# A ternary gated FFN with its two hidden products in three PSUM banks, its second layer three steps behind, and its second normalisation folded into the quantisation scale

### What is the reference?

```python
x = _layernorm(x + _L1_attn_ref(x, Wq, Wk, Wv, Wo, gamma, beta))
x = _layernorm(x + _L1_xattn_ref(16, 128, 512, w, u, x, ctx_2048))   # a WKV recurrence
x = _layernorm(x + _L1_ffn_ref(x, W_g, W_u, W_d))

def _layernorm(x, axis=-1, eps=1e-05):
    m = jnp.mean(x, axis=axis, keepdims=True)
    v = jnp.var(x, axis=axis, keepdims=True)
    return (x - m) / jnp.sqrt(v + eps)

def _L1_ffn_ref(x, W_g, W_u, W_d):          # W_g, W_u: (2048, 512), W_d: (512, 2048)
    def rms_norm(x, eps=1e-08):
        mean = jnp.mean(x, axis=-1, keepdims=True)
        var = jnp.var(x, axis=-1, keepdims=True)
        return (x - mean) / jnp.sqrt(var + eps)

    def activation_quant(x):
        s = 127.0 / jnp.max(jnp.abs(x), axis=-1, keepdims=True)
        return jnp.clip(jnp.round(s * x), -128, 127) / s

    def ternary_matmul(x, w):
        return jnp.matmul(x, jnp.sign(w).T)
    xq = activation_quant(rms_norm(x))
    g = jax.nn.silu(ternary_matmul(xq, W_g))
    u = ternary_matmul(xq, W_u)
    p = g * u
    return ternary_matmul(p, W_d)
```

### What does the change do?

- The gate and the up product take the banks `ring[0]`, `ring[1]`, `ps_num` in turn, so that each waits for the reader of another tile: the gate product of step n for the product of step n - 2, the up product for the scaled gate of step n - 1.
- The second layer (`back`) runs three steps behind and not two.
- The second normalisation of the FFN's input is left out as a pass. The maximum and the quantisation work on the rows of the layer norm before, and its reciprocal root is multiplied into the inverse scale. It is worked out from that norm's variance v, as the root of (v + 1e-8 (v + 1e-5)) / (v + 1e-5).
- VectorE multiplies (`product`) before it scales the next gate; ScalarE splits before it takes the next SiLU.
- The recurrence, statistics, quantisation, transposes, sign passes and table loads lie in other steps, mostly in smaller pieces. Four normalised rows go from GpSimd to VectorE.
- For FFN group 0, the maximum lies in head group 0, quantise in 1 and clip in 2 of the last attention group (before: statistics, normalise, and then maximum, quantise and clip).

```diff
-        slots = {3: [("zn", 2, 0), ("zn", 2, 1)], 4: [("zn", 2, 2), ("zn", 2, 3)], 10: [("kx", 3, 0), ("kx", 3, 1)],
-                 16: [("kx", 3, 2), ("kx", 3, 3)], 33: [("zn", 3, 0), ("zn", 3, 1)], 35: [("zn", 3, 2), ("zn", 3, 3)]}
-        for t in range(1, TG):
-            for k in range(TURNS):
-                slots[t * NB - TURNS + k] = [("ft", t, k)]
+        slots = {1: [("zn", 2, 0)], 2: [("zn", 2, 1)], 3: [("zn", 2, 2)], 5: [("zn", 2, 3)],
+                 7: [("kx", 3, 0)], 8: [("ft", 1, 0)], 9: [("ft", 1, 1)], 10: [("ft", 1, 2)], 11: [("kx", 3, 1)], 12: [("ft", 1, 3)],
+                 13: [("ft", 1, 4)], 14: [("kx", 3, 2)], 16: [("kx", 3, 3)],
+                 27: [("ft", 2, 0)], 28: [("ft", 2, 1)], 29: [("ft", 2, 2)], 30: [("ft", 2, 3)], 31: [("ft", 2, 4), ("zn", 3, 0)],
+                 32: [("zn", 3, 1)], 33: [("zn", 3, 2)], 34: [("zn", 3, 3)],
+                 43: [("ft", 3, 0)], 44: [("ft", 3, 1)], 45: [("ft", 3, 2)], 46: [("ft", 3, 3)], 47: [("ft", 3, 4)]}
...
+        trio = [ring[0], ring[1], ps_num]
+
+        def ps_g(n):
+            return trio[2 * n % 3]
+
         def ps_u(n):
-            return (ring[1], ps_num)[n % 2]
+            return trio[(2 * n + 1) % 3]
...
+            def in_power(r):
+                gps.wait_ge(F["in_var_ready"], 3 * r + 3)
+                gps.tensor_tensor(in_rstd[:, r], in_var[:], ln4.power[:], ALU.pow).then_inc(F["in_rstd_ready"], 1)
...
+            def keys_taken(c):
+                act.preload_act_table_set("natural_log_exp_and_others")
+                entries(3, c)
+
+            def denominators(c):
+                act.preload_act_table_set("natural_log_exp_and_others")
+                den_inverse(3, c)
+
             for n in range(TG * NB):
-                gates(n)
                 if n:
                     high(n - 1)
-                if n + 2 < NCH:
-                    signs(n + 2)
-                if n in (10, 16, 30):
-                    act.preload_act_table_set("natural_log_exp_and_others")
...
+                gates(n)
+                if n in (0, 1, 2, 4, 5, 6, 8, 9, 10, 12):
+                    signs(2 + (0, 1, 2, 4, 5, 6, 8, 9, 10, 12).index(n))
+                if n in (7, 11, 14, 16):
+                    keys_taken((7, 11, 14, 16).index(n))
+                if n in (17, 19, 23, 25):
+                    denominators((17, 19, 23, 25).index(n))
...
+            def x4_variances(r):
+                ln4.variances(dve, r)
+                dve.wait_ge(ln4.var_ready, r + 1)
+                if r:
+                    dve.wait_ge(F["in_rstd_ready"], r)
+                dve.reciprocal(in_part[:], ln4.var_eps[:]).then_inc(F["in_var_ready"], 1)
+                dve.scalar_tensor_tensor(in_var[:], ln4.var_eps[:], 1e-8, ln4.moments[:, :, 1], ALU.mult, ALU.add).then_inc(F["in_var_ready"], 1)
+                dve.wait_ge(F["in_var_ready"], 3 * r + 2)
+                dve.tensor_tensor(in_var[:], in_var[:], in_part[:], ALU.mult).then_inc(F["in_var_ready"], 1)
...
-                ln_in.statistics(dve, lambda i: rows[:, i], t)
-
-            def normalise(t):
-                dve.wait_ge(ln_in.rstd_ready, t + 1)
...
-                dve.tensor_reduce(top[:], xq[t], AX, ALU.max, apply_absolute_value=True).then_inc(F["quant"], 1)
...
+                dve.tensor_reduce(top[:], rows_in(t), AX, ALU.max, apply_absolute_value=True).then_inc(F["quant"], 1)
                 dve.wait_ge(F["quant"], t * 4 + 1)
                 dve.reciprocal(scale[:], top[:]).then_inc(F["quant"], 1)
...
+                dve.wait_ge(F["in_rstd_ready"], t + 1)
+                dve.scalar_tensor_tensor(scale_inv[:, t], top[:], 1.0 / 127.0, in_rstd[:, t], ALU.mult, ALU.mult).then_inc(F["quant"], 1)
...
                     if not more:
                         if m == 0:
-                            in_statistics(0)
+                            scales(0)
                         if m == 1:
-                            normalise(0)
+                            quantise(0)
                         if m == 2:
-                            scales(0)
-                            quantise(0)
                             clip(0)
...
             for n in range(TG * NB):
-                scaled_gate(n)
                 if n:
                     product(n - 1)
+                scaled_gate(n)
...
             def hidden(n):
                 t, i = n // NB, n % NB
                 part = slice(i % 4 * P, (i % 4 + 1) * P)
-                if n:
-                    pe.wait_ge(F["g_ready"], n)
+                if n == 1:
+                    pe.wait_ge(S["o_read"], TG * KT)
+                if n >= 2:
+                    pe.wait_ge(F["prod_ready"], n - 1)
                 if i == 0:
                     pe.wait_ge(F["evacuated"], t * TURNS + (KT if t else TURNS))
                 pe.wait_ge(F["w_signs"], 3 * (i // 4) + 1)
                 for kt in range(KT):
-                    last = nc.tensor.matmul(ring[0][:], gate_up[i // 4][:, 0, kt, part], xqT[t % 2][:, kt], start=kt == 0, stop=kt == KT - 1)
+                    last = nc.tensor.matmul(ps_g(n)[:], gate_up[i // 4][:, 0, kt, part], xqT[t % 2][:, kt], start=kt == 0, stop=kt == KT - 1)
                 last.then_inc(F["g_done"], 1)
-                if n == 1:
-                    pe.wait_ge(S["o_read"], TG * KT)
-                if n >= 2:
-                    pe.wait_ge(F["prod_ready"], n - 1)
+                if n:
+                    pe.wait_ge(F["g_ready"], n)
...
-                if n >= 2:
-                    back(n - 2)
+                if n >= 3:
+                    back(n - 3)
```

More of the change, by code:

```diff
@@ L397, in constants, with row_statistics, variances @@
         gps.wait_ge(self.power_ready, 1)
-    def statistics(self, dve, rows, n):
-        for i in range(self.count):
-            dve.bn_stats(self.stats[:, i], rows(i)).then_inc(self.stats_ready, 1)
+    def row_statistics(self, dve, row, i):
+        dve.bn_stats(self.stats[:, i], row).then_inc(self.stats_ready, 1)
+    def variances(self, dve, n):
         dve.wait_ge(self.stats_ready, n * self.count + self.count)
@@ L408, in statistics @@
         dve.tensor_scalar(self.var_eps[:], self.moments[:, :, 1], self.eps, None, ALU.add).then_inc(self.var_ready, 1)
+    def statistics(self, dve, rows, n):
+        for i in range(self.count):
+            self.row_statistics(dve, rows(i), i)
+        self.variances(dve, n)
     def power_step(self, gps, n):
@@ L1273, in powered_wkv_ternary @@
         w_loaded = [sem("d_w_loaded0"), sem("d_w_loaded1")]
-        F = {n: sem("f_" + n) for n in """w_signs xn_ready quant cols_ready xq_ready evacuated g_done u_done y_done g_ready silu_ready
+        F = {n: sem("f_" + n) for n in """w_signs in_var_ready in_rstd_ready quant cols_ready xq_ready evacuated g_done u_done y_done g_ready silu_ready
             prod_ready prod_high prod_split added out_stored out_ready last_ready shift_ready""".split()}
@@ L1453, in entry_values, with lower_keys @@
                 gps.tensor_tensor(entry_v[:, c % 2, :, 1:], entry[:, c % 2, :, 1:], vT[:, c].rearrange("p b q -> p b q"), ALU.mult).then_inc(S["ev_ready"], 1)
-            def lower_keys(t):
+            def lower_keys(t, rows=range(TB)):
                 if t + 1 < TG:
@@ L1460, in lower_keys @@
                     gps.wait_ge(S["table_ready"], 2 + KT)
-                for i in range(TB):
+                for i in rows:
                     gps.wait_ge(S["x3_ready"], t * TB + i + 1)
                     gps.tensor_tensor(xs[:, i], res[:, t % 2, i], ramp[:], ALU.add).then_inc(S["keys_ready"], 1)
+            def in_power(r):
+                gps.wait_ge(F["in_var_ready"], 3 * r + 3)
+                gps.tensor_tensor(in_rstd[:, r], in_var[:], ln4.power[:], ALU.pow).then_inc(F["in_rstd_ready"], 1)
             def x4_row(r, i):
@@ L1479, in _ @@
                             x4_row(t - 2, i)
-                    if t == TG - 1 and m == 0:
-                        ln_in.power_step(gps, 0)
+                        in_power(t - 2)
                 if t < TG - 1:
@@ L1490, in _ @@
             for n in range(TG * NB):
+                if n == 3:
+                    ln3.power_step(gps, TG - 1)
+                if n == 8:
+                    entry_values(3, 0)
+                if n == 12:
+                    entry_values(3, 1)
+                if n == 15:
+                    entry_values(3, 2)
+                if n == 18:
+                    entry_values(3, 3)
+                if n in (31, 44, 53):
+                    ln_out.power_step(gps, (31, 44, 53).index(n))
+                if n == 38:
+                    ln4.power_step(gps, 3)
                 if n:
                     low(n - 1)
[L1493 to L1496, removed]
+                if n == 5:
+                    lower_keys(TG - 1, (0, 1))
                 if n == 6:
+                    lower_keys(TG - 1, (2, 3))
+                if n == 12:
                     ln4.power_step(gps, 2)
[L1499 to L1514, removed]
```

(147 more changed lines are left out.)

22 lines of the change are left out of this document (9 added, 13 removed).

### Where does the old version spend its time?

How to read it: one execution, slowest core, us unless ns; L and a number is a source line. 1 busy time by engine, 2 the same in 40 slices (tenths; PEclk the granted TensorE clock), 3 DMA queues, 4 the chain that set the end, 5 groups by cost and what they waited for, 6 DMA issues and landing times. The chain is left out here.

```text
span 2318.4 us, 29481 instructions
## 1 busy us (share of the span) xinstructions
PE 2081.7 (90%) x11179; PEld 1652.3 (71%) x11200; DVE 1094.2 (47%) x1861; ACT 819.3 (35%) x1672; POOL 462.8 (20%) x372
## 2 busy tenths in 40 slices
PE   8999999999999996899967999997698878788896
PEld 6888888888888885688756788785576656455454
DVE  2333223333333335766655333222558778778653
ACT  4334333433343333222214322221435334554332
POOL 3001200300030001111011222221123336153332
PEclk9999999999999998999988999999899989899998
DMA  4012002000200003000014221010401011530000
GB/s 182 18 39 87 18 18 90 18 18 18 90 18 18 18 18 125 3 37 36 19 39 147 97 83 55 18 64 28 169 1 37 1 73 44 195 107 19 19 1 37
DMA packets 25920, 123.12 MB, mean 53 GB/s; under 512 B 3632, under 2 KB 3696, under 8 KB 14576
## 3 DMA queue, kind: packets, MB, share of 16 engines
q1 hardware_dynamic: 23408, 113.59, 13.3%
q10 hardware_dynamic: 2432, 8.46, 1.1%
HBM read 107.29 MB, written 14.75 MB: 53 GB/s over the span
## 5 line engine op out<-in xcount | busy, mean ns | idle before, releaser
L60 PE MATMUL a_ring<-a_xT_h,a_w_h 128*128 128x512 f32 x512 | 208.6, 407 | 5.6 <-POOL a_w_l L157 3.0
L249 DVE COPY a_kT<-a_ring 128x512 f32<-128x512 f32 x64 | 44.3, 692 | 332.5 <-PE a_ring L62 315.3
L62 PE MATMUL a_ring<-a_xT_h,a_w_l 128*128 128x512 f32 x512 | 200.4, 391 | 0.0
L61 PE MATMUL a_ring<-a_xT_l,a_w_h 128*128 128x512 f32 x512 | 199.9, 390 | 0.0
L157 POOL TENSOR_TENSOR a_w_l<-a_w_raw,a_w_h 128x512 fp32r<-128x512 f32 x64 | 80.5, 1299 | 596.0 <-ACT a_w_h L163 595.9
L1082 DVE TENSOR_TENSOR c_act_m<-c_act_f,c_mask_rows 128x512 f32<-128x512 f32 x64 | 44.3, 691 | 225.7 <-ACT c_act_f L971 219.2
L914 POOL TENSOR_TENSOR c_act_l<-c_act_m,c_act_h 128x512 fp32r<-128x512 f32 x64 | 82.7, 1292 | 293.7 <-ACT c_act_h L973 293.7
L1488 POOL TENSOR_TENSOR d_oT_l<-d_inv_o,d_oT_h 128x512 fp32r<-128x512 f32 x64 | 86.1, 1347 | 198.5 <-ACT d_oT_h L1628 198.5
L192 ACT ACTIVATE a_probs<-a_ps_s,a_negmax 128x128 f32<-128x128 f32 x256 | 90.7, 366 | 94.4 <-DVE a_negmax L256 94.4
L2183 PE MATMUL d_ps_s<-f_down,d_oT_h 128*128 128x512 f32 x256 | 112.7, 440 | 11.8 <-POOL d_oT_l L1488 9.2
L207 ACT ACTIVATE a_v<-a_ring 128x512 f32<-128x512 f32 x64 | 38.0, 597 | 219.0 <-PE a_ring L62 216.5
(11 more groups left out here) (357 smaller groups left out, 5255.8 us busy)
## 6 DMA issues: line engine op xcount, KB each, us to landing
a_xT_raw<-in_xT_dram SPq DMA_DIRECT2D x16, 1024.0 KB, 4.8
a_w_raw<-in_w_attn_dram SPq DMA_DIRECT2D x12, 1024.0 KB, 10.4
f_raw<-in_w_ternary_dram SPq DMA_DIRECT2D x12, 1024.0 KB, 4.9
c_res<-in_w_ffn_dram SPq DMA_DIRECT2D x32, 256.0 KB, 3.2
c_mask_rows<-c_mask_dram ACTq DMA_DIRECT2D x16, 512.0 KB, 3.6
a_w_raw<-in_w_attn_dram SPq DMA_DIRECT2D x16, 256.0 KB, 6.4
acc<-in_x_dram SPq DMA_DIRECT2D x1, 4096.0 KB, 21.7
b_c_raw<-in_ctxT_dram SPq DMA_DIRECT2D x4, 1024.0 KB, 6.1
```

The source lines that it names most:

```text
L60: nc.tensor.matmul(out, st_h, mv_h, start=first, stop=False)
L61: nc.tensor.matmul(out, st_h, mv_l, start=False, stop=False)
L62: return nc.tensor.matmul(out, st_l, mv_h, start=False, stop=last)
L249: dve.tensor_copy(kT[:, j % 2], ring[2 * (j % 2) + 1][:]).then_inc(k_ready, 1)
```

### How long did it take before?

| | |
|---|---|
| median of 3 runs | 2318.83 us (2317.04 to 2321.56) |
| profiled execution, its own time | 2320.07 us |
| its span | 2318.4 us |
| busy TensorE (matmul) | 2081.7 us, 90% |
| busy VectorE | 1094.2 us, 47% |
| busy ScalarE | 819.3 us, 35% |
| busy GpSimd | 462.8 us, 20% |
| mean granted clock of TensorE | 0.96 |

### What was predicted before the run?

TensorE was taken to bound the loop of 64 steps, which spent 286 us against 241 undisturbed; 24 us back there plus 4 us ahead of it made 28, from 2319 to 2291 us, range 2279 to 2304.

### Did it help?

The kernel now needs 1.6% less time.

The change takes 2282.01 us (median of 4 runs, 2279.94 to 2283.01), the kernel before, beside it, 2319.55 us: a ratio of 0.9835 (95% interval 0.9821 to 0.9849), or 37.5 us less. The profiled execution of the change took 2283.01 us, its span is 2281.3 us.

A forecast was written before the change was run, and what follows sets the result against it.

The forecast's parts named there:

- the bound: Loop of 64 steps: TensorE sets the pace, but not everywhere; an undisturbed step takes 3.61 us.
- the third bank: Loop: it lets the next gate product start without the scaled gate just before it; TensorE waited 12.9 us for that gate.
- the second layer being three steps behind: Loop: gives the low parts from GpSimd 3.6 us more; TensorE waited 9.2 us for them.
- less work on VectorE: VectorE loses a set of statistics and a normalisation for each token group; no size of its own.
- the sum: Whole kernel: 24 us from the loop and 4 us ahead of it, 28 us together, from 2319 to 2291 us.
- the term for the loop: Loop: most of those waits and a part of the clock's loss come back, 24 of the 45 us above the 241.
- The clock: Granted clock of 0.87 and 0.90 in the 80 us from 1980 us costs some more; a part comes back.
- The transposes: Loop: 27 groups of four, averaged at half of one measured 1.12 us, together 14 us.
- the clip of the first rows being moved: Ahead of the loop: TensorE waits 5.82 us for VectorE's clip; spread over three head groups, 4 us go.
- strongest way to end slower: Steps 7 to 25: five more table-load places on ScalarE, 12.8 us; about 2327 us if ScalarE sets the pace; slower 0.03.

### Why was the prediction right, and where its reason was wrong?

The time was predicted at 2291 us with a range of 2279 to 2304, and faster at 0.94; it is 2282.0. The direction, the bound and the place are right: TensorE bounds the loop of 64 steps, an undisturbed step is 3.61 us in both kernels, and nearly all of the gain lies in the loop, from whose step 1 to whose last matmul 290.9 us became 254.4.

**The main cause, which the prediction had not named.** The prediction gave the gain in the loop to the third bank, to the second layer being three steps behind, and to less work on VectorE; the new places of the extra work it mentioned only as something that might give nothing back. That step failed. The change with the old bank, order and distance put back took 2284.4 us (ratio 0.9844 to the kernel before, against 0.9835 for the whole change; the intervals overlap), and these parts alone took the kernel before from 2321.4 to 2306.4 us. The main cause is the spreading of the extra work (recurrence, statistics, quantisation, transposes and table loads in other steps, mostly in smaller pieces): alone it took the kernel before from 2322.5 to 2292.7 us, 29 of about 38 us. One thing that the spreading contains, an order on GpSimd, gives more than half of these 29 us when it is changed alone. The reciprocal roots of the normalisations are made on GpSimd, and there they stood behind the low part of the same step's product; the low part waits for ScalarE's high part, and that for a product which VectorE has only just made. VectorE, whose next instruction needed the root, stood still: 3.0 us each time, 5.2 us once, 23.2 us in seven waits. Its scaled gate and its product, which TensorE waits for, came that much later. With nothing but these roots moved ahead of the low part, the kernel took 2303.0 us against 2320.5 (ratio 0.9927, 0.991 to 0.9943), 17 us less; the seven waits fell to 0.8 us, and TensorE's wait for the scaled gate from 12.9 to 1.2 us. The other 12 us of the spreading stay open: TensorE waits less for the low parts and for ScalarE in it, and no run shows which moved piece does that. The Trainium skill says in TensorE: Matmul & The Clock Gate, Architectural detail, that ScalarE and VectorE are strictly first in, first out, and GpSimd likewise within each of its processors. The traces agree: GpSimd sat idle for 5.25 us ahead of a low part while a root behind it had its input ready for the last 1.9 us of them.

**What the prediction's own parts give.** The new banks, order, distance and the fold (the second normalisation left out as a pass), with all extra work in its old steps, took the kernel before from 2321.4 to 2290.9 us. That is 29 us by the ratio, and the sum had 28. That the size is right there is in part luck: the sum took it from the waits for the scaled gate and the low parts, which the banks and the third step were to end, but those gave 14 us alone, and the fold, which had no term of its own, as much again on top. The spreading then brought 9 to 10 us more. The parts overlap (14 + 11 + 29 is 54, not 38), since each takes away some of the same idle time. So main cause means here the part that gives the most alone, 29 us against 14 and 11, and that costs the most when it is taken out of the change, 9 to 10 us against 2 for the banks and the third step and 4 for the fold.

**The banks and the third step.** They treat the symptom. With the new banks, order and distance alone in the kernel before, TensorE's 12.9 us of waits for the scaled gate turned into 17.9 us of waits for the product, since both come from the same engine that stood still; the 9.2 us for the low parts did go. The gain is 14 us there, and 2 to 6 us where the extra work is already spread, which is hardly more than the noise of the ratios.

**The fold.** The prediction counted it as less work on VectorE. Alone it gave 11 us, on top of the spreading 7 (2284.4 us at 0.9844 against 2292.7 us at 0.9876), on top of the new banks 14, and on top of spreading and new banks 4 (2282.0 us at 0.9835 against 2287.2 us at 0.9852). A part of the 11 is probably again a wait: 8.2 us of VectorE's waits were for this normalisation's root, and they are gone with it. The amount of work did not set the time: with the fold alone VectorE was busy 13 us less in the loop, for 11 us, and in the whole change it was busy 187 us where it had been 186, for 38 us.

**The size.** The sum had 24 us for the loop, and it was 36.5 in the profiled pair. So the term for the loop was too small by a third of what was measured. Of 34.0 us idle on TensorE, 25.5 went, where the prediction counted on most of 22.1 us, its waits for the scaled gate and the low parts; the waits for ScalarE, 5.3 us, went too. The clock gave back 11.0 us of busy time for the same matmuls (granted 0.96 and then 0.99 over the loop), where only a small part of the 24 was left for it. By the Trainium skill, TensorE: Matmul & The Clock Gate, What's actually happening, the clock knows two levels, 1.2 and 2.4 GHz, and falls back to the lower where TensorE idles. The traces agree in kind: before, a stretch of 40 us with 8.6 us idle was granted 0.90, and in the change one with none 1.00. The total of the idle time does not decide alone: from 2020 to 2060 us the change had 4.9 us idle, 4.0 of them in one wait, and was granted 0.91, while the spreading alone had 5.1 us idle, at most 2.7 in one wait, and was granted 1.00. The transposes were put at 0.56 us a group and 14 us for 27 groups, though 27 times 0.56 is 15; in the change a step with one takes 4.04 us, 0.43 more than one without, which makes about 12.

**Ahead of the loop.** Four microseconds were expected from the clip of the first rows being moved. TensorE's wait for it fell from 5.82 to 1.63 us, as forecast, and from the group before to the loop's step 0 the change is 5.6 us quicker (it stands 3.1 us later than the kernel before at 1900 us and 2.5 us earlier at 2000 us). But step 1 begins at 2008.7 us in both, so nothing of the 4 us shows there. The output projection between them ran at the lower clock for longer (granted 0.81 in the 40 us from 1980 us, for 0.87 before). So of the 5.6 us about 3 are left, if the later start at 1900 us is counted as chance. One profiled execution cannot tell 3 us apart here: with the new banks, order and distance alone, which change nothing ahead of the loop, step 1 began at 2013.8 us.

**The danger named.** The prediction's strongest way to end slower was 12.8 us more of table loads on ScalarE, if ScalarE then set the pace. The loads did go from 6 to 16 in the loop, 7.7 to 20.5 us at 1.28 us each, and ScalarE's busy time from 127.4 to 141.2 us. It did not set the pace: in the loop of the change TensorE has no wait for ScalarE, where it had 5.3 us before. VectorE waits 13.7 us for the SiLU, but only 1.4 us of waits for the product reach TensorE. The Trainium skill gives the load 1,283 ns (ScalarE: Activation LUTs, What ACT_TABLE_LOAD costs), which the traces agree with. The Trainium skill adds about 1,380 ns of drain for every switch to another table set. Here a logarithm began 1.32 us after the SiLU before it had ended, so the switch cost its load alone, and the measurement decides.

### What carries over to other kernels?

Look for the short instruction that sits behind a long wait. When an engine waits for a small result of another, see whether its maker was idle, and what stood ahead of it in its queue: here a change of order of nine tiny operations was worth 17 us, at least as much as a new bank rotation and a longer pipeline, which gave 14. When an engine is late, ask first why it is late, before you add buffers against it; and count the parts of a change one by one, since two cures for the same idle time do not add.

### What did the runs show of the hardware that was not expected?

VectorE's passes over rows of 128x512 with one such operand took very different times. Ahead of the loop the clip of four rows took 1.43 us, with nothing on GpSimd beside it. At step 6 of the change the same four passes took 4.64 us, and the quantisation at step 5 took 4.75 us; GpSimd was at work beside them for 4.2 to 4.3 us on operations with two operands. VectorE in that stretch, and GpSimd beside it:

```profile
2025.96 4.75 DVE L1923 TENSOR_SCALAR d_v<-d_v,f_scale 128x512 f32<-128x512 f32 x4
...
2031.83 4.64 DVE L1928 TENSOR_SCALAR d_v<-d_v 128x512 f32<-128x512 f32 x4
```

```profile
2026.18 1.40 POOL L1508 TENSOR_TENSOR d_oT_l<-d_inv_o,d_oT_h 128x512 fp32r<-128x512 f32 x1 [3.14 <-ACT d_oT_h L1649]
2027.56 2.87 POOL L1480 TENSOR_TENSOR d_xs<-d_res,d_ramp 128x512 f32<-128x512 f32 x2
2032.05 1.32 POOL L1508 TENSOR_TENSOR d_oT_l<-d_inv_o,d_oT_h 128x512 fp32r<-128x512 f32 x1 [1.62 <-ACT d_oT_h L1649]
2033.35 2.85 POOL L1480 TENSOR_TENSOR d_xs<-d_res,d_ramp 128x512 f32<-128x512 f32 x2
```

The kernels of this case have the clip on the same tile with less beside it. In the change, for a later token group, it took 2.49 us beside one low part of 1.32 us. In the kernel with the old banks, order and distance but with the spreading and the fold, GpSimd did nothing beside the clip of that group, and it took 1.42 us:

```profile
2118.91 1.42 DVE L1923 TENSOR_SCALAR d_v<-d_v 128x512 f32<-128x512 f32 x4
```

So it is GpSimd's work beside it that goes with the longer time, and not the tile or the step. VectorE is not always the one that takes longer: in the kernel before, a clip that had been running for 0.8 us when a low part began took 1.42 us, and the low part took 1.73 instead of about 1.3. The Trainium skill says that the two engines share their interfaces to SBUF, with contention for VectorE's two-port modes and for its instructions with two inputs in SBUF (GPSIMD Engine Reference, 8. Key points). The traces agree in kind; which mode these passes ran in, they do not show. The largest wait left in the change stands right behind these passes: 4.0 us of TensorE, for a row that VectorE reads after the clip.
